# Half of the first expert's weights behind the first gathers, and x copied from memory to memory

**Profile.** The page is one execution under the profiler, slowest core; times in us unless marked ns, Lnnn a source line. Parts: engine busy times, 40 slices in busy tenths (PEclk is TensorE's granted clock), DMA queues, the critical chain, the costliest instruction groups (busy, mean ns, idle before and its releaser), DMA issues.

```text
span 2259.4 us, 39542 instructions; the slowest of 8 cores (2211.4 to 2259.4 us)
## 1 busy us (share of the span) xinstructions
PE 1978.9 (88%) x14435; PEld 1355.5 (60%) x14554; DVE 616.5 (27%) x1402; ACT 599.6 (27%) x1145; POOL 635.4 (28%) x561
## 2 busy tenths in 40 slices
PE   3178989999999999996689729999999999999997
PEld 3054747575757575764445426666666666676765
DVE  7511212121111111212787861111111111111111
ACT  4012222222222222222567712222222221222221
POOL 3023131313131313121454613232323231323221
PEclk9999999999999999997999959999999999999999
DMA  9977969595959595913332677787877777878731
GB/s 245 210 168 117 169 108 177 105 177 110 178 107 180 105 183 105 179 20 93 123 122 79 152 156 145 133 160 129 162 132 157 137 159 131 158 136 162 132 69 21
DMA packets 83115, 310.08 MB, mean 137 GB/s; under 512 B 39664, under 2 KB 39664, under 8 KB 71664
## 3 DMA queue, kind: packets, MB, share of 16 engines
q0 software_dynamic: 66224, 256.15, 63.5%
q1 hardware_dynamic: 16704, 51.39, 6.7%
HBM read 1289.00 MB, written 67.11 MB: 600 GB/s over the span
## 4 chain that ended last, share of the span: by engine, by line
PE 72%; DMA 15%; DVE 4%; issue 4%; SPq 2%; ACT 2%; DVEq 0%; another core or an unknown queue 0%; POOL 0%; ACTq 0%; POOLq 0%
PE psc L926 25%; PE ps L852 20%; PE ps L848 20%; DMA arena<-w,idx 11%; PE ps L1401 3%; SPq L611 2%; DMA x1acc<-arena 2%; PE ps L1336 1%; DMA arena<-x1acc 1%; PE psc L840 1%; DMA xnrows<-arena 1%; PE ps L859 1%; PE ps L863 1%; SPq L604 1%; DVE arena L1158 0%
## 5 line engine op out<-in xcount | busy, mean ns | idle before, releaser
L926 PE MATMUL psc<-arena 128*128 128x512 bf16 x2496 | 574.3, 389 | 50.7 <-DMA arena<-w,idx 47.4
L848 PE MATMUL ps<-arena 128*128 128x256 bf16 x4096 | 533.3, 273 | 12.8 <-DVE arena L997 7.0
L852 PE MATMUL ps<-arena 128*128 128x256 bf16 x4096 | 532.8, 273 | 0.0
L997 DVE TENSOR_TENSOR arena<-ps,arena 128x256 bf16<-128x256 f32 (+1 forms) x576 | 261.6, 454 | 901.3 <-PE ps L852 663.8
L926 PEld LDWEIGHTS psc<-arena 128*128 128x128 bf16 x2560 | 253.2, 100 | 349.5 <-issue 71.0
L848 PEld LDWEIGHTS ps<-arena 128*128 128x128 bf16 x4096 | 398.7, 98 | 69.9 <-issue 17.4
L852 PEld LDWEIGHTS ps<-arena 128*128 128x128 bf16 x4096 | 401.8, 98 | 47.4
L964 ACT ACTIVATE arena<-ps 128x256 bf16<-128x256 f32 (+1 forms) x576 | 234.1, 407 | 666.8 <-PE ps L848 591.0
L229 POOL DMA_INDIRECT arena<-w,idx x192 | 191.3, 996 | 729.1 <-PE ps L852 613.3
L1004 DVE TENSOR_SCALAR arena<-psc,cs 128x512 f32<-128x512 f32 x80 | 60.1, 751 | 583.3 <-PE psc L926 583.3
L977 ACT ACTIVATE arena<-psc,cs 128x512 f32<-128x512 f32 x80 | 55.0, 687 | 495.7 <-PE psc L926 495.7
(11 more groups left out here) (233 smaller groups left out, 1167.6 us busy)
## 6 DMA issues: line engine op xcount, KB each, us to landing
arena<-w POOLq DMA_DIRECT2D x32, 512.0 KB
arena<-x1acc SPq DMA_DIRECT2D x32, 512.0 KB, 4.3
arena<-x SPq DMA_DIRECT2D x16, 512.0 KB, 13.9
xnrows<-arena SPq DMA_DIRECT2D x32, 256.0 KB, 13.5
x1acc<-arena SPq DMA_DIRECT2D x16, 512.0 KB, 39.9
y<-arena SPq DMA_DIRECT2D x16, 512.0 KB, 4.8
arena<-w,idx POOLq DMA_INDIRECT x288
arena<-xnrows,gidx POOLq DMA_INDIRECT x80, 15.9
```

Source lines behind the costliest of these rows:

```text
L848: mm = t.matmul(pa[:, 0:256], w[:, dc * 512 + q:dc * 512 + q + 128], x[:, dc * 256:(dc + 1) * 256], start=(dc == 0), stop=(dc == NCH - 1))
L852: mm = t.matmul(pb[:, 0:256], w[:, 4096 + dc * 512 + q:4096 + dc * 512 + q + 128], x[:, dc * 256:(dc + 1) * 256], start=(dc == 0), stop=(d ...
L926: mm = t.matmul(banks(m, n)[half], m.h[:, f * 256 + n * 128:f * 256 + (n + 1) * 128], m.w2[row(i) % 2][f // 2][:, lo:lo + 512], start=(f = ...
L997: v.tensor_tensor(out, ps[2 * (n % 2) + 1][:, 0:N], m.sil[n % 3][:, 0:N], ALU.mult).then_inc(m.s_h, 1)
```

**Old kernel.**

| what | before |
|---|---|
| time, median of 3 runs | 2261.2 us (2260.54 to 2374.94) |
| the profiled execution's own time | 2260.93 us |
| its span (slowest core, core 6) | 2259.4 us |
| spans of the 8 cores | 2211.4 to 2259.4 us |
| TensorE matmul busy | 1978.9 us, 88% of the span |
| chain that ended last | TensorE 72%, DMA 15%, VectorE 4% |
| in the chain: DMA x1acc<-arena | 2% |
| in the chain: DMA arena<-w,idx | 11% |

**Task.**

```python
x = x + 0.5 * moe(layernorm(x))
x = x + attention(layernorm(x))       # top 8 earlier rows of each row, GELU behind
x = x + 0.5 * moe(layernorm(x))

def moe(x):                            # 8 experts, hidden width 2048, top 2 per row
    weights, idx = top_k(softmax(x @ gate_w.T), 2)
    weights = weights / sum(weights)
    for e in experts:
        out[e] = (silu(x @ w1[e].T) * (x @ w3[e].T)) @ w2[e].T
    return sum over k of weights[k] * out[idx[k]]
```

**Modification.** In the first mixture only pieces 0 and 1 of expert 0 are read ahead of routing; pieces 2 and 3 are issued behind the first three gathers. The copy of x to the accumulator goes from x's own memory, once the three gathers have landed; the gathers no longer wait for it, and the first add to the accumulator does. In both mixtures `first_weights` issues pieces 0 and 1, then w2, then pieces 2 and 3.

```diff
@@ first_weights (both mixtures)
     g.wait_ge(r.ready13, 1)
-    for c in range(NP13):
+    for c in range(NP13 // 2):
         g.wait_ge(m.s_piece[c], 16 * (nth * NB + 4 * (nth + 1)))
         piece13(g, m, 0, c, end13).then_inc(m.s_piece[c], 16)
     g.wait_ge(r.ready2, 1)
     for c in range(NP2):
         piece2(g, m, 0, c, end2).then_inc(m.s_piece2[0][c], 16)
+    for c in range(NP13 // 2, NP13):
+        g.wait_ge(m.s_piece[c], 16 * (nth * NB + 4 * (nth + 1)))
+        piece13(g, m, 0, c, end13).then_inc(m.s_piece[c], 16)
@@ first_stage, on_sync
+        for n in range(3):
+            sync.wait_ge(m.s_xg[n], 16)
         for b in range(NT):
-            s_copy = m.s_x1early if b < NXE else m.s_x1late
-            sync.dma_start(out=m.d_x1[b * 128:(b + 1) * 128, :], in_=m.xt[b]).then_inc(s_copy, 16)
+            sync.dma_start(out=m.d_x1[b * 128:(b + 1) * 128, :],
+                           in_=m.d_x[b * 128:(b + 1) * 128, :]).then_inc(m.s_x1, 16)
@@ first_stage, on_gpsimd
-        for c in range(NP13):
+        for c in range(NP13 // 2):
             for q in range(4):
                 first_piece13(g, m, c, q).then_inc(m.s_piece[c], 16)
         for b in range(8):
             g.wait_ge(s_row[b], 16 * 2)
-        g.wait_ge(m.s_x1early, 16 * NXE)
         route_gpsimd(g, m, r, 0)
-        g.wait_ge(m.s_x1late, 16 * (NT - NXE))
+        for c in range(NP13 // 2, NP13):
+            for q in range(4):
+                first_piece13(g, m, c, q).then_inc(m.s_piece[c], 16)
         first_weights(g, m, r, 0)
@@ ffn_gpsimd, ahead of the first add
             if n == 0 and gi == 0:
                 g.wait_ge(r.sidx, 1)
+                g.wait_ge(m.s_x1, 16 * NT)
```

More of the change, by code:

```diff
@@ L218, in __init__ @@
             nc, es, "ffn", "p1 p3 silu h yp ya yd tp te ht hev")
-        self.s_x1early, self.s_x1late = sems(nc, es, "x1copy", "early late")
+        self.s_x1 = sems(nc, es, "x1", "copy")[0]
         self.s_gain, self.s_bias = sems(nc, es, "pro", "gain bias")
```

**Effect.** Slower: a run takes 2.3% more time than it did.

| what | after |
|---|---|
| time, median of 4 runs | 2315.75 us (2312.65 to 2319.82) |
| ratio to the kernel before | 1.0233, 95% interval 1.0192 to 1.0275 |
| the profiled execution's own time | 2312.65 us |
| its span (slowest core, core 5) | 2311.1 us |
| spans of the 8 cores | 2277.1 to 2311.1 us |

The change made the kernel 2.3% slower. Of the kernel before the ratio implies 2315.75 / 1.0233 = 2263 us, so the loss is 53 us; 20 us were forecast.

What follows compares the result with a forecast made beforehand. The prediction took the DMA queues to bound the kernel around the change and TensorE afterwards, so both delays stay: 12 us in the first mixture plus 8 us in the second, 20 us, giving 2281 us, range 2260 to 2298.

Steps and rivals of the forecast that it cites:

- 25 us for x: First mixture, behind the gathers: copying all 8.4 MB of x at q1's about 339 GB/s takes 25 us of the queues.
- The weights' term: First mixture, behind the gathers: 23.5 us for half of w1/w3 and 23.5 us for w2, at q0's about 178 GB/s.
- The first matmul might begin at 128 us: Expert 0, first mixture: the first matmul may begin at 128 instead of 134 us, a gain then lost before group 8.
- the loss fall on group 8: First mixture: group 8 of 16 waits for w2, so the second product starts at 178 instead of 165.9 us, 12 us lost.
- a skipped piece ends in its queue's order: In first_weights: skipped reloads of pieces 2 and 3 end only after w2 ahead of them, so group 8 waits for w2.
- The 8 us of the second mixture: Second feed-forward: the new order makes group 8 begin at about 1382 instead of 1374.7 us, 8 us later.
- The idle queues: First mixture, before the gathers go at about 84 us: the DMA queues stand idle for some 10 to 15 us.
- The way to a gain that the prediction named: Weights served ahead of x: w2 lands near 140 us, group 8 starts about 9 us earlier than before, time 2260 us.

**Why the prediction was wrong.**

The forecast was 2281 us, 20 us slower; measured were 2315.75 us, 53 us slower by the ratio. The direction was right, and TensorE does wait for the first weights in full DMA queues, as forecast. The size was wrong, and so was the place of the longest wait; the miss lies in the first mixture.

The main cause of the outcome is the copy of x to the accumulator: read from memory instead of SBUF it takes the DMA queues nearly twice as long, and it now runs in the stretch in which TensorE has nothing to do but wait for the first expert's weights. With that copy alone put back as it was, and all else of the change kept, the ratio was 1.005 instead of 1.023, and block 2 of the first mixture began at 215.7 instead of 257.3 us (208.2 in the kernel before; means of the 8 cores).

Point by point:

- **The step that failed: "25 us for x".** The prediction took q1's mean rate over the whole kernel, 339 GB/s, for a transfer that the kernel before did not have: its q1 traffic had SBUF at one end. For those two ends the rate was about right: alone in the queues the store from SBUF ran at 353 GB/s, but the copy between memories at 161 GB/s. The queue rows of the two kernels (queue, packets, MB, share of 16 engines), 55 to 131 us before and 84 to 200 us after, set the two copies side by side:

```profile
q1 hardware_dynamic: 2901, 9.45, 36.3%
```

```profile
q1 hardware_dynamic: 512, 8.39, 37.2%
```

  Before, 36.3% of 76 us is 27.6 us for 9.45 MB, or 24.5 us for the 8.39 MB of x; after, 37.2% of 116 us is 43 us for them. The term was 18 us short.
- **The weights' term was short as well.** I had 47 us for half of w1/w3 and w2, at 178 GB/s. With the copy kept out of their way they took from 89 to 145 us, 56 us, and q0 moved 2.36 MB from 95 to 110 us, 157 GB/s. Beside the copy all of it, x included, took from 89 to 197 us, 108 us instead of 72: 18 us for x, 9 for the weights by themselves, and some 9 more that the weights lose while they run beside the copy (108 - 43 - 56). A weight packet took 0.60 us there against 0.40 us in the kernel before.
- **The first matmul might begin at 128 us, and began at 172 us.** The sum hid this, as the prediction added the transfers up and let the loss fall on group 8 (of 16, the first that needs the later half of w1/w3). How the queues share the engines it did not price. While both had work, they moved equally many packets: the old copy came in 4 KB packets and left the weights 75% of the engines' time (75 to 95 us), the new one came in 32 KB packets and left them 31% (125 to 144 us). The Trainium skill, "DMA: Bandwidth & Descriptors", section "Queues, rings and completion order", says that a DMA engine goes round its queues packet by packet. The trace agrees: 160 packets of one queue and 160 of the other between 125 and 144 us.
- **That a skipped piece ends in its queue's order held.** Reloads that move nothing, issued at 94 us, released TensorE at 172.2 us, when the piece issued ahead of them had landed. With the order inside `first_weights` alone put back (all four pieces, then w2), the wait before group 8 vanished in both mixtures, and the kernel gained 10.4 us before block 2 and 9.4 us in the second mixture.
- **The 8 us of the second mixture held.** It lost 9.0 us, and group 8 came 24 us behind the issue of w2, where 23.5 us and landing were forecast. No copy of x runs there, and there the forecast's rate for q0 held.
- **The idle queues held.** 10 to 15 us were forecast; in the kernel after the DMA share was 0.10 from 72 to 74 us and zero until 86 us. The row of 75 to 83 us (last two columns: share, GB/s):

```profile
75.00:83.00 8.00, 5.33 (x32) 3.33 (x32) 7.25 (x36) 0.00 (x0) 0.00 (x0) 1.00 0.00 0
```

  With the copy let go from 55 us on, without the wait for the gathers, block 2 began 17 us earlier. The rest of the loss stayed, since the copy's queue time did.
- **The way to a gain that the prediction named,** the weights served ahead of the copy, was built too: with the copy behind w2 the second product came at 161.9 us, 2.6 us earlier than before, but the first add and the loads behind it then waited for x, block 2 began at 237.6 us, and the ratio was 1.019.
- **A small part is TensorE's clock.** After the new wait before group 8 the granted clock stood at 0.50 (197.4 to 200 us), the lower of its two levels, and the eight groups from there took 214.2 - 197.4 = 16.8 us, against 14.2 us at the higher level. At group 0 it stood at 0.50 too, after 78 us of waiting, but there the kernel before had it as well (133.9 to 138 us), so nothing was lost.

What is not settled: how the 41.6 us that the copy cost divide between its source and its new place, since a copy from SBUF behind the gathers was not run (the new source alone, at the old place, cost 22 us at block 2); how the 7.5 us at block 2 that remain with the old copy divide between the split of w1/w3 and the order, and how the 18 us of the copy divide between its source and its packets beyond what 4 KB rows showed (37 us of queue time instead of 43).

**What to carry to other kernels.**

Where the DMA queues are already full ahead of a wait, taking work out of that wait can cost more than it saves if the same bytes come back at a dearer rate, or at a later hour, in the same queues: count the queue time between the last idle moment and the transfer that ends the wait, and take each transfer's rate from one with the same two ends. Look at packet sizes as well as bytes where two queues compete, and put nothing that TensorE waits for, not even a load that moves nothing, behind a large transfer in the same queue.

**What the runs showed of the hardware.**

- A copy from memory to memory ran at about half the speed of a store from SBUF: 12 GB/s of one DMA engine with 32 KB packets and 14 GB/s with 4 KB packets, against 24 GB/s, each beside weight loads. With the queues to itself it moved 2.10 MB in 13 us (161 GB/s, copy behind w2), where the store from SBUF moved 3.53 MB in 10 us (353 GB/s, copy of x undone). All 8 cores ran it at the same time; what one core alone would reach was not tried.
- A contiguous 512 KB copy between two arrays in memory went out in 32 KB packets, each with a small one of under 512 B (512 in all for 8.39 MB); rows taken 16 apart made 4 KB packets of the same bytes (2304 in all with the small ones).
- Packets of one queue became slower beside the large ones of another: 0.60 us for a weight packet beside 32 KB packets, 0.46 beside 4 KB ones, 0.39 with the queues to itself.
